# Attention over sorted histories on one core: the second layer and what follows it one tick earlier

## The chip, the cores and the metric

One of the eight cores of one Trainium2 chip runs the whole kernel. The metric is the device time of one execution, in microseconds, the median of several runs.

## What is computed

512 rows, each with a history of 200 items of which about half are masked out, are scored against the row's own item by a small network; the histories are pooled by a softmax of the scores, and a three-layer network with batch normalisation runs on the pooled rows. The reference, cut:

```
cur  = concat([mat_table[mid], cat_table[cat]])
hist = concat([mat_table[historical_mid], cat_table[historical_cat]])
comb = concat([cur_e, hist, cur_e - hist, cur_e * hist], axis=2)
h = sigmoid(comb @ lau_w1 + lau_b1)
h = sigmoid(h @ lau_w2 + lau_b2)
aw = (h @ lau_w3 + lau_b3)[..., 0]
scores = softmax(where(mask == 1, aw, NEG), axis=-1) * maskf
lau = einsum('bt,bte->be', scores, hist)
x = concat([user, cur, lau, hmean])
x = leaky_relu(bn(bn(x) @ mlp_w1 + mlp_b1)); x = leaky_relu(bn(x @ mlp_w2 + mlp_b2))
out = x @ mlp_w3 + mlp_b3
```

## The kernel before

**Setup.** The kept items of each row are packed to the front of its history, the rows are ranked by length and dealt out to 32 *units*. A unit holds 16 rows in four *quarters* of four rows (`a` 0 to 3), and thirteen *tiles* of 128 history items: four for quarter 0, three for each other (`SORTED.tiles`). There are 128 quarters, numbered `q` = 4 n + a for unit n. (`GENERAL` is the plan for histories that don't fit; these inputs take `SORTED`.)

**One quarter.** What is done to a quarter, with the line of the kernel before:

1. GpSimd (POOL) gathers rows of the tables into `hist`, one indirect DMA for 128 rows (`gather`, L510). `mat_table` rows are all gathered, 13 DMAs a unit; of the category rows only a part, 5 a unit in units 0 to 27 and 7 in units 28 to 31. The others are made on TensorE.
2. *Categories* (L727): 16 matmuls (8 in quarters 0 and 1 of the late units) of one-hot matrices, which VectorE makes (L1242), with a bfloat16 split of the table; VectorE adds the parts into `hist` (L1214, semaphore `cats_taken`).
3. *Turns* (L694): three or four transposes of `hist` tiles into the bank `ps_hist`; ScalarE copies them to `hist_t` (L946, `hist_taken`).
4. *First layer* (L666): for each half m of the 256 outputs four matmuls, one for each row, with that row's own weights `w_row` from VectorE (L1275), into the banks `ps_z1[0][m]`; ScalarE's tanh of the half into `t1` (L935, four instructions a half, `t1_ready` counts halves).
5. *Second layer* (L714): two matmuls, one for each half of `t1`, summed in `ps_z2`; one tanh into `t2` (L955).
6. *Scores* (L678): four matmuls into 32 partitions each of `ps_soft`.
7. Once per unit: mask and minimum on VectorE (L1258, L1265), Exp on ScalarE (L961), sum, scaling and transpose to `weights` on VectorE (L1221 to L1232), *pooling* on TensorE (L705, 13 matmuls into 32 partitions each), a copy on ScalarE (L967), the *flip* (L721) and a copy to `pooled_t` (L1286).

float32 matmuls stand in the profile twice each, as two passes.

**What sets the order.** Nothing schedules at run time. `walk` calls `tick(t)` for t = 0 to 127 and for `LAG` = 6 more ticks, on each of TensorE, ScalarE and VectorE, with the same t; `then(t)` adds setup work to the first 24 ticks. In tick t an engine does for quarter t - lag each of its operations, `t.ago(lag)`. Each engine runs its list in order, and semaphores alone tie the engines. On TensorE a tick is: first layer (lag 2), scores (4), turns (1), pooling (8, where that quarter is a quarter 0), second layer (3), flip (9), categories (0). Its wait for `t1_ready` stands once, ahead of both halves of the second layer. GpSimd isn't in the ticks: it gathers unit after unit, and waits only for a free slot of the ring of four units (`pooled`) and for the indices that ScalarE copies (`copy_idx`).

**The end.** `mlp1` starts the final network on TensorE between the last ticks, and `hold` issues a few matmuls whose result nobody reads. Both stand at fixed ticks: `mlp1(0,(0,))` two ticks after the last quarter, six matmul passes and three `hold` matmuls at the tick of the last scores, ahead of the last pooling.

Of the kernel before, what the change touches and what calls it, by code (L numbers as in the profile page):

```python
# [14 lines left out]
P = 128  # L15
# [13 lines left out]
LAG = 6  # L29
# [82 lines left out]
def rec_kernel(nc, r_uid, r_mid, r_cat, r_historical_mid, r_historical_cat, r_mask, user_table,  # L112
# [10 lines left out]
    with ctx:  # L123
# [526 lines left out]
        def tensor_loop(pe, plan):  # L650
# [4 lines left out]
            def tick(t):  # L655
                z = t.ago(2)
                if z.within:

                    wait(pe, hist_taken, z.q + 1)
                    wait(pe, w_row_ready, z.q + 1)  # L660
                    for m in range(M1):
                        wait(pe, t1_ready, M1 * (z.q - 1) + m + 1)
                        at = 0
                        for g in range(G):
                            first, width = plan.windows[z.a][g]
                            last = pe.matmul(ps_z1[0][m][:, at:at + width], w_row[:, z.two, g, m * P:(m + 1) * P],  # L666
                                             hist_t[:, z.pair, g, first:first + width], start=True, stop=True)
                            at += width
                        last.then_inc(z1_done, 1)
                z = t.ago(4)  # L670
# [12 lines left out]
                if isinstance(t.q, int) and t.q == quarters + 3:  # L683
# [5 lines left out]
                z = t.ago(1)  # L689
                if z.within:  # L690
                    wait(pe, gathered[z.slot][z.a], z.arrived())
                    wait(pe, cats_taken, z.q + 1)
                    for k, u in enumerate(plan.tiles[z.a]):
                        last = pe.transpose(ps_hist[:, k * P:(k + 1) * P], hist[:, z.slot, u, :], ident[:, :])  # L694
                    last.then_inc(hist_flipped, 1)
                z = t.ago(8)
# [35 lines left out]
                if isinstance(t.q, int) and t.q == quarters + 2:  # L732
# [174 lines left out]
        def scalar_loop(act, plan):  # L907
# [14 lines left out]
            def tick(t):  # L922
                if isinstance(t.q, int) and t.q == 5:
                    std(act, 0, 2, 1)
                z = t.ago(2)
                if z.within:
# [13 lines left out]
                z = t.ago(1)  # L940
                if z.within:

                    wait(act, hist_flipped, z.q + 1)
                    wait(act, z1_done, M1 * (z.q - z.a - 4 * (plan.pairs - 1)))
                    tiles = plan.tiles[z.a]
                    act.activation(hist_t[:, z.pair, :, W * tiles.start:W * tiles.stop].rearrange(  # L946
                        "p g (u c) -> p u g c", c=W),
                        ps_hist[:, 0:P * len(tiles)].rearrange("p (u g c) -> p u g c", g=G, c=W),
                        ACT.Copy).then_inc(hist_taken, 1)
                z = t.ago(3)  # L950
                if z.within:
                    wait(act, z2_done, z.q + 1)
                    wait(act, scores_done, z.q - 1)
                    total = sum(w for _, w in plan.windows[z.a])
                    act.activation(t2[:, z.two, 0:total], ps_z2[:, 0:total], ACT.Tanh, bias=z2_bias[:, :],  # L955
                                   scale=0.25).then_inc(t2_ready, 1)
                z = t.ago(7)
                if z.a == 0 and z.within:
                    wait(act, neg_scores_ready, z.n + 1)
                    wait(act, weights_ready, z.n)  # L960
                    act.activation(exps[:, 0:per_unit * W], neg_scores[:, 0:per_unit * W], ACT.Exp, scale=-1.0,  # L961
                                   bias=neg_max[:, :], accum_out=exp_sum[:, :]).then_inc(exps_ready, 1)
                z = t.ago(8)
                if z.a == 0 and z.within:
                    wait(act, pooled, z.n + 1)
                    wait(act, rows_flipped, z.n)
                    act.activation(pooled_rows[:, :], pool_rows, ACT.Copy).then_inc(rows_ready, 1)  # L967
                    after = t.ago(8 - 4 * plan.ring)
                    if not isinstance(after.q, int) or after.within:
                        copy_idx(after)  # L970
# [21 lines left out]
            def then(t):  # L992
# [10 lines left out]
                if plan.halves == 1 and t == SPREAD[0] + 1:  # L1003
                    act.wait_ge(slots_turned, 4)

# [195 lines left out]
        def vector_loop(dve, plan):  # L1201
# [5 lines left out]
            def tick(t):  # L1207
# [9 lines left out]
                z = t.ago(8)  # L1217
# [34 lines left out]
                if plan.halves == 1 and t.q == 4 * units + 2:  # L1252
# [3 lines left out]
                z = t.ago(7)  # L1256
# [22 lines left out]
                z = t.ago(9)  # L1279
# [216 lines left out]
```

## Time and profile before

| what | value |
|---|---|
| runs, median (lowest to highest) | 828.19 us (828.02 to 828.47), 3 runs |
| profiled execution, own time | 825.26 us |
| its span | 823.5 us |
| TensorE busy (matmuls) | 783.3 us, 95% |
| TensorE weight loads busy | 618.2 us, 75% |
| VectorE busy | 630.1 us, 77% |
| GpSimd busy | 587.4 us, 71% |
| ScalarE busy | 446.8 us, 54% |
| mean granted TensorE clock | 0.995 |

The span is the profiled time from the first to the last instruction; the run's own time is 1.8 us more. A "busy" TensorE says little by itself, since matmuls overlap and their ends are modelled, so the starts of successive groups of instructions are read instead: the distance from the first start of a group to the first start of the next is what the group took from the engine.

### The profile page before, as it was taken

What the parts mean: (1) busy time and instruction counts of PE and PEld (TensorE: products, weight loads), DVE (VectorE), ACT (ScalarE), POOL (GpSimd) and SP (SyncE); (2) the same over time, 40 slices, a digit from 0 to 9 for tenths busy, and PEclk for the clock granted to TensorE, in tenths of its full rate; (3) what the DMA queues carried; (4) which work ended last, traced back from release to release, by engine and by line L of the source; (5) the groups of instructions that cost most, each with busy time, mean ns of one, the idle gap of its engine ahead of it and who ended that gap; (6) DMA issues with size and microseconds to landing.
All of it is one profiled execution on the core that took longest, in us unless ns stands there. A gap on an engine that the chain in (4) does not pass through costs nothing.

```text
span 823.5 us, 20536 instructions
## 1 busy us (share of the span) xinstructions
PE 783.3 (95%) x7295; PEld 618.2 (75%) x7297; DVE 630.1 (77%) x2152; ACT 446.8 (54%) x1477; POOL 587.4 (71%) x684
## 2 busy tenths in 40 slices
PE   3489999999999999999999999999999999999997
PEld 2257777787878878878888788888887887788743
DVE  6599999857777777777787877777777777777645
ACT  5236555536555556555555655555556556665622
POOL 6577777777777777777777777777777777777401
PEclk9999999999999999999999999999999999999998
DMA  7233233323543333233333323233633232232100
GB/s 175 40 43 39 39 40 40 39 35 37 36 45 39 41 39 38 37 36 39 39 41 39 42 40 39 40 36 34 37 42 40 40 41 40 41 40 28 20 1 0
DMA packets 44434, 32.89 MB, mean 40 GB/s; under 512 B 16922, under 2 KB 33958, under 8 KB 44326
## 3 DMA queue, kind: packets, MB, share of 16 engines
q0 software_dynamic: 19072, 19.57, 26.4%
q1 hardware_dynamic: 25110, 11.53, 5.7%
q8 instruction: 61, 1.00, 0.5%
q14 instruction: 47, 0.39, 0.2%
q10 hardware_dynamic: 144, 0.41, 0.2%
HBM read 31.33 MB, written 0.14 MB: 38 GB/s over the span
## 4 chain that ended last, share of the span: by engine, by line
POOL 68%; issue 22%; PE 5%; DVE 3%; DMA 1%; ACT 1%; SPq 0%; POOLq 0%; DVEq 0%
POOL hist L510 67%; PE ps_z L625 1%; PE ps_z L714 1%; PE ps_z L666 1%; DMA tok_raw<-in_r_historical_cat 1%; DVE bn_raw L1085 0%; DMA hist<-in_L_rec_mat_table,idx_ring 0%; PE ps_z L642 0%; PE ps_hist L727 0%; ACT mask_term L1029 0%; DVE key L1168 0%; DVE shift L1173 0%; PE ps_soft L795 0%; DVE moving L1167 0%; PE ps_pool L705 0%
## 5 line engine op out<-in xcount | busy, mean ns | idle before, releaser
L510 POOL DMA_INDIRECT hist<-in_L_rec_mat_table,idx_ring x416 | 400.2, 962 | 132.4 <-issue 126.5
L935 ACT ACTIVATE t<-ps_z,z_bias 128x102 f32<-128x102 f32 (+12 forms) x1024 | 258.3, 364 | 194.0 <-PE ps_z L666 194.0
L666 PE MATMUL ps_z<-hist_t,w_row 128*128 128x102 f32 (+12 forms) x2048 | 250.7, 276 | 1.3 <-DVE w_row L1275 0.9
L666 PEld LDWEIGHTS ps_z<-hist_t,w_row 128*128 128x128 f32 x2048 | 238.8, 192 | 2.7 <-issue 2.4
L1242 DVE TENSOR_SCALAR one_hot<-cat_rows,cat_id 125x256 bf16<-125x256 f16 (+1 forms) x1024 | 214.0, 298 | 4.2 <-DMA cat_rows<-cat_slots 4.2
L1275 DVE SCALAR_TENSOR_TENSOR w_row<-w_raw,cur_t,ps_z 128x256 f32<-128x256 f32 x512 | 210.8, 472 | 0.0
L714 PE MATMUL ps_z<-t,w_sb 128*128 128x403 f32 (+3 forms) x512 | 203.4, 520 | 0.0
L727 PEld LDWEIGHTS ps_hist<-cat_part,one_hot 125*128 125x128 bf16 x1984 | 167.9, 99 | 47.2 <-issue 42.4
L510 POOL DMA_INDIRECT hist<-in_L_rec_cat_table,idx_ring x168 | 162.1, 965 | 51.2 <-issue 51.2
L727 PE MATMUL ps_hist<-cat_part,one_hot 125*128 125x192 bf16 x1984 | 184.9, 246 | 6.0 <-ACT hist_t L946 3.1
L1214 DVE TENSOR_REDUCE hist<-ps_hist 128x128 f32<-128x384 f32 (+1 forms) x128 | 69.6, 544 | 112.2 <-PE ps_hist L727 111.9
L955 ACT ACTIVATE t<-ps_z,z_bias 128x462 f32<-128x462 f32 (+3 forms) x128 | 78.0, 609 | 121.4 <-PE ps_z L714 121.4
L714 PEld LDWEIGHTS ps_z<-t,w_sb 128*128 128x128 f32 x512 | 87.1, 190 | 47.2 <-issue 29.4
L694 PE MATMUL ps_hist<-ident,hist 128*128 128x128 f32 x416 | 73.3, 289 | 0.8 <-DVE hist L1214 0.4
L946 ACT ACTIVATE hist_t<-ps_hist 128x384 f32<-128x384 f32 (+1 forms) x128 | 72.5, 566 | 0.1
L694 PEld LDWEIGHTS ps_hist<-ident,hist 128*128 128x128 f32 x416 | 43.3, 141 | 21.9 <-issue 16.5
L678 PE MATMUL ps_soft<-t,w_alt 128*32 128x102 f32 (+12 forms) x1024 | 49.7, 265 | 0.5 <-ACT t L955 0.5
L705 PE MATMUL ps_pool<-hist,weights 128*32 128x128 f32 x832 | 33.8, 276 | 3.1 <-DVE weights L1232 3.0
L705 PEld LDWEIGHTS ps_pool<-hist,weights 128*32 128x32 f32 x832 | 25.4, 109 | 9.0 <-issue 9.0
L678 PEld LDWEIGHTS ps_soft<-t,w_alt 128*32 128x32 f32 x1024 | 20.2, 108 | 14.1 <-ACT t L955 1.4
L1265 DVE CUSTOM_DVE_ANT_0 neg_scores<-ps_soft,mask_term 128x416 f32<-128x416 f32 x32 | 18.9, 592 | 12.9 <-DVE mask_term L1258 7.0
L1286 DVE COPY pooled_t<-ps_pool 128x16 f32<-128x16 f32 x64 | 8.5, 180 | 25.0 <-PE ps_pool L721 25.0
(174 smaller groups left out, 365.0 us busy)
## 6 DMA issues: line engine op xcount, KB each, us to landing
cat_rows<-cat_slots SPq DMA_DIRECT2D x31, 250.0 KB
hist<-in_L_rec_mat_table,idx_ring POOLq DMA_INDIRECT x416, 3.4
hist<-in_L_rec_cat_table,idx_ring POOLq DMA_INDIRECT x168, 2.4
mw<-in_L_rec_mlp_w SPq DMA_DIRECT2D x1, 768.0 KB, 5.7
w_raw<-in_L_rec_lau_w SPq DMA_DIRECT2D x1, 512.0 KB, 5.7
mw<-in_L_rec_mlp_w SPq DMA_DIRECT2D x1, 512.0 KB, 6.7
tok_raw<-in_r_mask ACTq DMA_DIRECT2D x1, 400.0 KB, 3.2
tok_raw<-in_r_historical_mid SPq DMA_DIRECT2D x1, 400.0 KB, 4.1
```

The costliest lines, as they stand in the source:

```text
L510: pool.indirect_dma_start(dst, None, table[:, :], bass.IndirectOffsetOnAxis(idx, axis=0)).then_inc(done, 16)
L666: last = pe.matmul(ps_z1[0][m][:, at:at + width], w_row[:, z.two, g, m * P:(m + 1) * P], hist_t[:, z.pair, g, first:first + width], start= ...
L678: last = pe.matmul(ps_soft[W * g:W * (g + 1), first:first + width], w3_alt[:, :, :].rearrange("p i x -> p (i x)"), t2[:, z.two, at:at + wi ...
L694: last = pe.transpose(ps_hist[:, k * P:(k + 1) * P], hist[:, z.slot, u, :], ident[:, :])
L714: last = pe.matmul(ps_z2[:, 0:total], w2_sb[:, m, :], t1[:, z.two, m, 0:total], start=(m == 0), stop=(m == M1 - 1))
L727: last = pe.matmul(ps_hist[:, u * 3 * E:(u + 1) * 3 * E], one_hot[:, t.two, chunk, u * P:(u + 1) * P], cat_part[:, chunk, :, :].rearrange( ...
L935: last = act.activation(t1[:, z.two, m, at:at + width], ps_z1[0][m][:, at:at + width], ACT.Tanh, scale=0.5, bias=z1_bias[:, m, bass.ds(z.r ...
L946: act.activation(hist_t[:, z.pair, :, W * tiles.start:W * tiles.stop].rearrange("p g (u c) -> p u g c", c=W), ps_hist[:, 0:P * len(tiles)] ...
L955: act.activation(t2[:, z.two, 0:total], ps_z2[:, 0:total], ACT.Tanh, bias=z2_bias[:, :], scale=0.25).then_inc(t2_ready, 1)
L1214: dve.tensor_reduce(hist[:, z.slot, last - count:last, E:D], ps_hist[:, 0:count * 3 * E].rearrange("p (u a e) -> p u e a", a=3, e=E), AX.X ...
L1242: last = dve.tensor_scalar(one_hot[:, t.two, chunk, 0:count * P].rearrange("p (k g c) -> p k g c", g=G, c=W), cats, cat_id[0:KP, chunk:chu ...
L1275: last = dve.scalar_tensor_tensor(out=w_row[:, z.two, g, :], in0=w_prod, scalar=cur_t[:, bass.ds(z.row(g), 1)], in1=ps_base[:, 0:H1], op0= ...
```

## The change

`LAG` goes from 6 to 5. The operations keep their work; their lags and their places in a tick change. On TensorE the list of a tick is now: turns (lag 1), scores (3), pooling (7), second layer (2), flip (8), categories (0), first layer (1). The wait for `t1_ready` stands ahead of each half of the second layer. ScalarE's list follows: copy of the turns (1), second tanh (2), Exp (6), pooled rows (7), indices, first tanh (1). On VectorE the softmax steps move by one tick. The fixed places of `mlp1` and `hold` move with the last quarter. The index copy of unit 8 is issued in `then`, where its table is known to be ready. The diff, cut (the ScalarE and VectorE parts are the same kind of move):

```diff
-LAG = 6
+LAG = 5
 ...
             def tick(t):
-                z = t.ago(2)
+                z = t.ago(1)
                 if z.within:
-
-                    wait(pe, hist_taken, z.q + 1)
-                    wait(pe, w_row_ready, z.q + 1)
-                    for m in range(M1):
-                        wait(pe, t1_ready, M1 * (z.q - 1) + m + 1)
-                        ...
-                        last.then_inc(z1_done, 1)
-                z = t.ago(4)
+                    wait(pe, gathered[z.slot][z.a], z.arrived())
+                    wait(pe, cats_taken, z.q + 1)
+                    for k, u in enumerate(plan.tiles[z.a]):
+                        last = pe.transpose(ps_hist[:, k * P:(k + 1) * P], hist[:, z.slot, u, :], ident[:, :])
+                    last.then_inc(hist_flipped, 1)
+                z = t.ago(3)
 ...
-                z = t.ago(8)
+                z = t.ago(7)
                 if z.a == 0 and z.within:
 ...
-                z = t.ago(3)
+                z = t.ago(2)
                 if z.within:
-                    wait(pe, t1_ready, M1 * (z.q + 1))
                     wait(pe, t2_ready, z.q)
                     total = sum(w for _, w in plan.windows[z.a])
                     for m in range(M1):
+
+                        wait(pe, t1_ready, M1 * z.q + m + 1)
                         last = pe.matmul(ps_z2[:, 0:total], w2_sb[:, m, :], t1[:, z.two, m, 0:total],
 ...
-                z = t.ago(9)
+                z = t.ago(8)
 ...
-                if isinstance(t.q, int) and t.q == quarters + 2:
+                z = t.ago(1)
+                if z.within:
+
+                    wait(pe, hist_taken, z.q + 1)
+                    wait(pe, w_row_ready, z.q + 1)
+                    for m in range(M1):
+                        wait(pe, t1_ready, M1 * (z.q - 1) + m + 1)
+                        ...
+                        last.then_inc(z1_done, 1)
+                if isinstance(t.q, int) and t.q == quarters + 1:
 ...
-                z = t.ago(8)
+                z = t.ago(7)
                 if z.a == 0 and z.within:
                     wait(dve, exps_ready, z.n + 1)
 ...
-                z = t.ago(7)
+                z = t.ago(6)
                 if z.a == 0 and z.within:
                     dve.tensor_scalar(mask_term[:, 0:width], slot_level[:, 0:width],
 ...
+                    copy_idx(At(plan, 0, 4 * SINCE[1]))
```

TensorE between the categories of one tick and the next, in the tick with a pooling (the last such: it pools unit 30; `ps_z` from `t` is the second layer, `ps_soft` the scores). Before:

```order
L678 MATMUL ps_soft<-t,w_alt 32x126
L678 MATMUL ps_soft<-t,w_alt 32x114
L678 MATMUL ps_soft<-t,w_alt 32x112
L678 MATMUL ps_soft<-t,w_alt 32x110
L694 MATMUL ps_hist<-ident,hist 128x128 x3
L705 MATMUL ps_pool<-hist,weights 32x128 x13
L714 MATMUL ps_z<-t,w_sb 128x378 x2
```

With the change:

```order
L661 MATMUL ps_hist<-ident,hist 128x128 x3
L671 MATMUL ps_soft<-t,w_alt 32x126
L671 MATMUL ps_soft<-t,w_alt 32x114
L671 MATMUL ps_soft<-t,w_alt 32x112
L671 MATMUL ps_soft<-t,w_alt 32x110
L691 MATMUL ps_pool<-hist,weights 32x128 x13
L701 MATMUL ps_z<-t,w_sb 128x378 x2
```

The turns now stand ahead of the scores, so scores and pooling are neighbours. The first layer (not shown) stands ahead of each piece in both kernels: counted from the categories, it has not moved. The second layer has: its quarter is now the one whose first layer has just been issued, where before it was the quarter ahead of that.

ScalarE from the copy of the last quarter's turns to the last Exp. Before:

```order
L946 ACTIVATE hist_t<-ps_hist 128x3x4x32
L955 ACTIVATE t<-ps_z,z_bias 128x378
L967 ACTIVATE pooled_rows<-ps_pool 128x128
L935 ACTIVATE t<-ps_z_0_0,z_bias 128x102
L935 ACTIVATE t<-ps_z_0_0,z_bias 128x106 x2
L935 ACTIVATE t<-ps_z_0_0,z_bias 128x107
L935 ACTIVATE t<-ps_z_0_1,z_bias 128x102
L935 ACTIVATE t<-ps_z_0_1,z_bias 128x106 x2
L935 ACTIVATE t<-ps_z_0_1,z_bias 128x107
L955 ACTIVATE t<-ps_z,z_bias 128x403
L955 ACTIVATE t<-ps_z,z_bias 128x421
L961 ACTIVATE exps,exp_sum<-neg_scores,neg_max 128x416
```

With the change:

```order
L932 ACTIVATE hist_t<-ps_hist 128x3x4x32
L941 ACTIVATE t<-ps_z,z_bias 128x403
L968 ACTIVATE t<-ps_z_0_0,z_bias 128x102
L968 ACTIVATE t<-ps_z_0_0,z_bias 128x106 x2
L968 ACTIVATE t<-ps_z_0_0,z_bias 128x107
L968 ACTIVATE t<-ps_z_0_1,z_bias 128x102
L968 ACTIVATE t<-ps_z_0_1,z_bias 128x106 x2
L968 ACTIVATE t<-ps_z_0_1,z_bias 128x107
L941 ACTIVATE t<-ps_z,z_bias 128x421
L947 ACTIVATE exps,exp_sum<-neg_scores,neg_max 128x416
```

When the last turns are copied, one second tanh (378 columns, quarter 125) and the copy of unit 30's pooled rows are already done, which before stood behind that copy.

## Rows read from the trace of the kernel before

**Rows 1.** The page: busy time, and the chain that ended last by engine.

```profile
PE 783.3 (95%) x7295; PEld 618.2 (75%) x7297; DVE 630.1 (77%) x2152; ACT 446.8 (54%) x1477; POOL 587.4 (71%) x684
...
POOL 68%; issue 22%; PE 5%; DVE 3%; DMA 1%; ACT 1%; SPq 0%; POOLq 0%; DVEq 0%
```

**Rows 2.** Busy time by stretch: from:to length, PE, PEld, DVE, ACT, POOL, clock.

```profile
50.00:100.00 50.00, 45.79 (x418) 37.62 (x419) 47.95 (x145) 29.28 (x90) 38.73 (x38) 1.00 0.29 37
...
400.00:500.00 100.00, 100.00 (x959) 81.81 (x957) 76.97 (x270) 57.74 (x197) 75.93 (x80) 1.00 0.32 38
```

**Rows 3.** TensorE in order of time, ticks 61 to 64: start, us, operation, count.

```profile
403.55 1.52 PE L714 MATMUL ps_z<-t,w_sb 128*128 128x403 f32 x4
404.90 0.30 PE L721 MATMUL ps_pool<-stack,pooled_rows 128*128 128x32 f32 x2
...
411.70 1.95 PE L666 MATMUL ps_z<-hist_t,w_row 128*128 128x91 f32 x16
...
413.90 0.55 PE L694 MATMUL ps_hist<-ident,hist 128*128 128x128 f32 x3
414.28 1.72 PE L714 MATMUL ps_z<-t,w_sb 128*128 128x462 f32 x4
415.83 1.49 PE L727 MATMUL ps_hist<-cat_part,one_hot 125*128 125x192 bf16 x16
417.16 1.96 PE L666 MATMUL ps_z<-hist_t,w_row 128*128 128x97 f32 x16
419.04 0.40 PE L678 MATMUL ps_soft<-t,w_alt 128*32 128x126 f32 x8
419.38 0.55 PE L694 MATMUL ps_hist<-ident,hist 128*128 128x128 f32 x3
419.85 1.06 PE L705 MATMUL ps_pool<-hist,weights 128*32 128x128 f32 x26
420.84 1.54 PE L714 MATMUL ps_z<-t,w_sb 128*128 128x378 f32 x4
422.22 1.49 PE L727 MATMUL ps_hist<-cat_part,one_hot 125*128 125x192 bf16 x16
```

**Rows 4.** GpSimd in order of time: the first and the last of 584 gathers into hist.

```profile
34.27 0.96 POOL L510 DMA_INDIRECT hist<-in_L_rec_mat_table,idx_ring  x1 [5.93 <-ACT idx_ring L918]
773.20 0.94 POOL L510 DMA_INDIRECT hist<-in_L_rec_mat_table,idx_ring  x1 [0.30 <-issue]
```

**Rows 5.** Waits, 226 to 228 us: who <- for what: us, times, longest.

```profile
PE ps_hist L694 <- DMA hist<-in_L_rec_mat_table,idx_ring: 0.3, 1, 0.3
```

**Rows 6.** Waits, 761 to 780 us: the one for a transfer.

```profile
PEld ps_hist L694 <- DMA hist<-in_L_rec_mat_table,idx_ring: 0.4, 1, 0.4
```

**Rows 7.** TensorE in order of time, the end of the ticks.

```profile
766.46 0.55 PE L694 MATMUL ps_hist<-ident,hist 128*128 128x128 f32 x3
...
782.26 1.62 PE L714 MATMUL ps_z<-t,w_sb 128*128 128x403 f32 x4
783.72 0.30 PE L721 MATMUL ps_pool<-stack,pooled_rows 128*128 128x32 f32 x2
...
786.49 1.12 PE L625 MATMUL ps_z<-x,mw 64*128 64x512 f32 x2
787.54 0.39 PE L678 MATMUL ps_soft<-t,w_alt 128*32 128x102 f32 x8
```

**Rows 8.** VectorE in order of time: weights in two ticks, and w_row of tick 63.

```profile
161.18 0.61 DVE L1232 STREAM_TRANSPOSE weights<-exps 128x416 f32<-128x416 f32 x1
...
415.18 1.65 DVE L1275 SCALAR_TENSOR_TENSOR w_row<-w_raw,cur_t,ps_z 128x256 f32<-128x256 f32 x4
...
418.95 0.61 DVE L1232 STREAM_TRANSPOSE weights<-exps 128x416 f32<-128x416 f32 x1
```

**Rows 9.** TensorE in order of time: the last pooling that waited over 1 us.

```profile
161.94 1.03 PE L705 MATMUL ps_pool<-hist,weights 128*32 128x128 f32 x26 [1.15 <-DVE weights L1232]
```

**Rows 10.** ScalarE in order of time: the first tanh of quarter 62.

```profile
418.32 2.00 ACT L935 ACTIVATE t<-ps_z,z_bias 128x97 f32<-128x97 f32 x8 [1.01 <-PE ps_z L666]
```

More of the change, by code:

```diff
@@ L682, in tick @@
                     last.then_inc(scores_done, 1)
-                if isinstance(t.q, int) and t.q == quarters + 3:
+                if isinstance(t.q, int) and t.q == quarters + 2:
                     mlp1(pe, 0, (1,))
@@ L688, in tick @@
                     hold(pe, ps_hist, 3)
[L689 to L695, printed above, removed]
-                z = t.ago(8)
+                z = t.ago(7)
                 if z.a == 0 and z.within:
@@ L731, in tick @@
                     last.then_inc(cats_done, 1)
-                if isinstance(t.q, int) and t.q == quarters + 2:
+                z = t.ago(1)
[4 more added lines that the diff above has]
+                        wait(pe, t1_ready, M1 * (z.q - 1) + m + 1)
+                        at = 0
+                        for g in range(G):
+                            first, width = plan.windows[z.a][g]
+                            last = pe.matmul(ps_z1[0][m][:, at:at + width], w_row[:, z.two, g, m * P:(m + 1) * P],
+                                             hist_t[:, z.pair, g, first:first + width], start=True, stop=True)
+                            at += width
+                        last.then_inc(z1_done, 1)
+                if isinstance(t.q, int) and t.q == quarters + 1:
                     pe.wait_ge(x0_ready, 2)
@@ L924, in tick @@
                     std(act, 0, 2, 1)
-                z = t.ago(2)
+                z = t.ago(1)
+                if z.within:
+                    wait(act, hist_flipped, z.q + 1)
+                    wait(act, z1_done, M1 * (z.q - z.a - 4 * (plan.pairs - 1)))
+                    tiles = plan.tiles[z.a]
+                    act.activation(hist_t[:, z.pair, :, W * tiles.start:W * tiles.stop].rearrange(
+                        "p g (u c) -> p u g c", c=W),
+                        ps_hist[:, 0:P * len(tiles)].rearrange("p (u g c) -> p u g c", g=G, c=W),
+                        ACT.Copy).then_inc(hist_taken, 1)
+                z = t.ago(2)
+                if z.within:
+                    wait(act, z2_done, z.q + 1)
+                    wait(act, scores_done, z.q - 1)
+                    total = sum(w for _, w in plan.windows[z.a])
+                    act.activation(t2[:, z.two, 0:total], ps_z2[:, 0:total], ACT.Tanh, bias=z2_bias[:, :],
+                                   scale=0.25).then_inc(t2_ready, 1)
+                z = t.ago(6)
+                if z.a == 0 and z.within:
+                    wait(act, neg_scores_ready, z.n + 1)
+                    wait(act, weights_ready, z.n)
+                    act.activation(exps[:, 0:per_unit * W], neg_scores[:, 0:per_unit * W], ACT.Exp, scale=-1.0,
+                                   bias=neg_max[:, :], accum_out=exp_sum[:, :]).then_inc(exps_ready, 1)
+                z = t.ago(7)
+                if z.a == 0 and z.within:
+                    wait(act, pooled, z.n + 1)
+                    wait(act, rows_flipped, z.n)
+                    act.activation(pooled_rows[:, :], pool_rows, ACT.Copy).then_inc(rows_ready, 1)
+                    after = t.ago(7 - 4 * plan.ring)
+                    if plan.halves == 2 or after.within and after.n != SINCE[1]:
+                        copy_idx(after)
+                z = t.ago(1)
                 if z.within:
@@ L939, in tick @@
                         last.then_inc(t1_ready, 1)
[L940 to L956, printed above, removed]
-                z = t.ago(7)
[L958 to L962, printed above, removed]
-                z = t.ago(8)
[L964 to L970, printed above, removed]
             if plan.halves == 1:
@@ L1216, in tick @@
                                       AX.X, ALU.add).then_inc(cats_taken, 1)
-                z = t.ago(8)
+                z = t.ago(7)
                 if z.a == 0 and z.within:
@@ L1251, in tick @@
                     norm_inputs(dve, own_chain, 0, [user_t[:, :], cur_t[:, :]])
-                if plan.halves == 1 and t.q == 4 * units + 2:
+                if plan.halves == 1 and t.q == 4 * units + 1:
                     dve.wait_ge(pooled_taken, units - 1)
                     pooled_moments(dve, own_chain, 0)
-                z = t.ago(7)
+                z = t.ago(6)
                 if z.a == 0 and z.within:
@@ L1278, in tick @@
                     last.then_inc(w_row_ready, 1)
-                z = t.ago(9)
+                z = t.ago(8)
                 if z.a == 0 and z.within:
```

6 lines of the change are left out of this document (removed).

## The prediction

> **What bounds the kernel now.** The page gives TensorE 95% of the span, but also says that the chain that ended last runs 68% over POOL [rows 1]: two candidates, so both are followed through the run. The stretches show two regimes: until 100 us VectorE is busy 47.95 of 50 us, and from 400 to 500 us TensorE 100 of 100, VectorE and GpSimd about three quarters [rows 2]. That a busy TensorE is a full one is read from starts. In the tick that begins at 411.70 and the one at 417.16 each group starts where the one before can at the earliest: first layer 1.88 us for 16 passes, scores 0.34, turns 0.38, second layer 1.55 for 462 columns, categories 1.33 [rows 3]. There is no hole for a wait. So TensorE sets the pace, 5.2 to 6.4 us a tick.
>
> GpSimd never waits either: 584 gathers from 34.27 to 774.14 us are 1.27 us each, with 0.3 of "issue" before each [rows 4]. It is ahead of TensorE, and the change gives it nothing to wait for or to skip, so 774.14 is fixed. Two places show where its transfers bind: the turns of quarter 29 at 226.9 us wait 0.3 us for a landing [rows 5], those of quarter 125 at 766.46 wait for one too [rows 6]. After the first place TensorE falls behind GpSimd, in the last four units, where more is gathered and less is made, GpSimd falls behind TensorE. **Between these two marks the time is given by transfers; a faster TensorE would only wait longer at 766.46, a slower one pushes that mark out.** The gain can only come from what is left to do after it.
>
> **What moves on TensorE.** Both kernels have the first layer right behind the categories; that it stands at the end of a tick is a name. From there the order was scores, turns, (pooling), second layer of the quarter before; it is turns, scores, (pooling), second layer of the quarter whose first layer has just run. No matmul is added or removed.
>
> *The ordinary tick, three of four.* The switch from full-width matmuls to those of 32 outputs costs a gap: turns to pooling take 0.47 where turns to second layer take 0.38 [rows 3], so 0.09 to 0.10. One full pass of the first layer is (1.88 - 0.10)/16 = 0.11. Turns behind the first layer have no switch ahead: 3 x 0.11 = 0.33 for 0.38, minus 0.05. The second layer behind the scores pays for its first weight load: 783.72 - 782.26 = 1.46 for 403 columns at the end, where it does stand behind scores [rows 7], against 404.90 - 403.55 = 1.35 behind turns [rows 3], plus 0.10. Sum plus 0.05 a tick, 0.15 a unit.
>
> *The tick with a pooling.* Scores and pooling become neighbours, so two switches go. Counted from the start of the first layer, C = 417.16, pooling starts at 2.69 [rows 3]. Without waits it could start at 1.78 + 0.33 + 0.10 + 0.25 = C + 2.46 (scores 0.34 less the switch behind them, an estimate from these rows). But the weights end at 418.95 + 0.61 = C + 2.40 [rows 8], and a pooling that waits starts 161.94 - 161.79 = 0.15 after their end [rows 9, 8]: C + 2.55. This gives 0.14 a unit back. The second layer behind pooling is unchanged.
>
> By the Trainium skill ("TensorEngine Tiling (Array Packing)", section Tiling Modes) changing the tiling mode drains the TensorE. The rule taken alone would give only the two switches, 0.19 us a unit and some 6 us in all; the rows above show what stands against it.
>
> So the steady unit changes by 0.15 - 0.14 = **+0.01 us**. Over the 24 units between the marks that is 0.24 us; the wait at 766.46 is 0.2 to 0.4 us. I take it as covered.
>
> *New waits.* The second half of the second layer now needs a tanh of the same tick. Quarter 62: the first layer's last pass ends at 419.04 - 0.10 = 418.94 = T, the eighth tanh at 418.32 + 2.00 = 420.32 = T + 1.38 [rows 10]; with the 0.15 of above it may start at T + 1.53. TensorE comes there at 0.33 + 0.10 + 0.31 + 0.10 + 2 x 0.34 = T + 1.52. It fits, with nothing to spare. For the 462 columns it is as tight, for 421 there is one more turn ahead, and for 378 the pooling; so two ticks a unit are tight. Behind the waiting matmul stand the categories and the next first layer, which ScalarE waits for: a delay there is a delay of the tick. The tick with the mask is new company for `w_row`: it ends at 416.83, 5.13 after its C = 411.70 [rows 8, 3], and the first layer needs it at about C + 5.5, so 0.2 us remain with the latency. Turns wait for `cats_taken`, which comes 1 us earlier. ScalarE copies turns after the tanh, by about T + 1.9; categories need them at T + 2.2. These cost nothing while those margins hold.
>
> *The start.* TensorE now has a second layer, about 1.35 us, done one tick earlier. In the first 100 us VectorE sets the pace [rows 2], so this fits into TensorE's waits. At the turns of quarter 29 it has that much less left to do, and is there at about the same time as before.
>
> **The end, from 766.46 [rows 7].** All durations are those above, with 1.79 for a first layer without switch.
> - Tick 126: 0.33 + 0.10 + 0.31 + 0.10 + 1.55 + 1.32 = 3.71, so C = 770.17; first layer to 771.96.
> - Tick 127: pooling at C + 2.55 = 772.72, 0.99, second layer 1.38, categories 1.32: 776.41; first layer to 778.20. The last landing isn't late for the turns here: its gather ends at 774.14.
> - Tick 128: 0.33 + 0.10 + 0.31 + 0.10 + 1.35, flip 0.14: 780.53; first layer of quarter 127 to 782.32.
> - Tick 129: scores 0.41, half of the second layer 0.10 + 0.71: 783.54; the other half waits for tanh, 782.32 + 1.41 + 0.15 = 783.88, a new hole of 0.34; to 784.59. `mlp1` 787.54 - 786.49 = 1.05 [rows 7]: the last scores at 785.64.
>
> Before, they start at 787.54. **1.90 us earlier.** From there the same work follows: the passes of `mlp1` and `hold` stand between the last scores and the last pooling in both, and the chain over VectorE, Exp and weights is no longer than before. This is the moved second layer (1.4) and 0.5 of changed holes.
>
> Sum against the profiled execution: 825.26 - 1.9 = 823.4. The median of the runs is 2.9 us above that execution, and I take the same step: 828.19 - 1.9 = 826.3; with 0.1 for the uncertain 0.24, **826.4**. A measurement of this kernel can tell about 0.2% from no change, 1.66 us, and the forecast stands just beyond it.
>
> **Rivals.**
> 1. *The tight tanh.* If the way from the eighth tanh to the matmul is 0.15 longer than taken, 48 tight ticks between the marks lose 0.15 each, 7.2 us; less 1.9 that is 5.3 slower, 833.5; at 0.10 it is 2.9 slower, 831.1. It turns at 0.04. For it: the margin is 0.01. Against it: the latency is read, 0.15, and tanh times in this trace repeat to 0.01. A mild form, 0.03 to 0.05 per tight tick, gives 827.7 to 828.6: no change.
> 2. *The start gives nothing.* If TensorE's early waits grow by what it has done ahead (setup work of VectorE falls on another tick relative to the softmax steps), it reaches quarter 29 up to 1.35 late, and all later marks with it: 827.4 to 827.9. For it: the weights are already late there, 1.15 us in tick 20 [rows 9]. Against it: the mark of rows 5 has 0.3 of wait to give.
> 3. *The switches are worth what the rule says and the landings move too.* The landing at 226.9 is a single late one; if it comes earlier or the gathers pack closer, TensorE's own pace counts in part: 823.5 to 825.5. For it: nothing but that such a late landing need not repeat. Against it: 774.14 stays.
>
> **How the numbers follow.** The forecast has 0.52, with a range of its own of 825.7 to 827.1: 0.42 beyond the bound on the fast side, 0.10 within it. Rival 1 has 0.24, half mild (same) and half slower. Rival 2 has 0.18: 0.13 same, 0.05 slower where it meets part of rival 1. Rival 3 has 0.06, faster. So faster 0.48, same 0.35, slower 0.17. The range is 825.2 to 830.0: it leaves out most of rival 3 and the upper part of rival 1, about 0.15.
>
> **What would show it.** Starts of turns in successive units in the middle of the run 22.65 to 22.70 us apart as before; pooling 2.55 behind the first layer; second layer 1.45 behind scores and no wait for `t1` over 0.05 us; the turns of quarter 125 at about 766.5 still waiting for a transfer; the last scores at about 785.6 instead of 787.54. Units of 22.8 us and waits of L701 for ScalarE would prove rival 1; a first mark well after 226.9 with units of 22.67 rival 2. I am wrong if TensorE stands idle for ScalarE or VectorE in more than one tick a unit, or if the turns of quarter 125 start without a wait and later than 767.

## The result, and the profile after the change

The changed kernel takes **834.0 us** (median of 7 runs, 831.3 to 836.8) beside 828.6 (828.0 to 829.2) for the kernel before: ratio 1.0068, 95% interval 1.0049 to 1.0086. It is 0.7% slower. The forecast was 826.4 with a range of 825.2 to 830.0, and a chance of 0.17 for slower. The profiled execution has a span of 832.2 us for 823.5, 8.7 more. The medians lie 5.4 apart because the profiled execution of the kernel before, 825.26 us, is 3.3 faster than its median here, while that of the changed kernel is its median. What the other executions of the kernel before lose, no trace shows. The sections below account for the 8.7.

The page of the changed kernel, busy time and the chain that ended last:

```profile
PE 787.1 (95%) x7295; PEld 612.2 (74%) x7297; DVE 631.1 (76%) x2152; ACT 447.6 (54%) x1477; POOL 588.6 (71%) x684
...
PE 83%; DVE 4%; issue 1%; POOL 0%; ACT 0%; DVEq 0%; ACTq 0%
```

Busy times have hardly moved, but the chain, before 68% POOL [rows 1], is now 83% TensorE. TensorE is now so late that after 100 us it waits for no transfer. Where it became late is read from the stretches [rows 2]:

```profile
50.00:100.00 50.00, 42.20 (x359) 32.74 (x358) 42.89 (x128) 26.72 (x80) 38.47 (x38) 0.97 0.29 36
400.00:500.00 100.00, 100.00 (x975) 80.56 (x974) 77.86 (x273) 57.57 (x198) 75.91 (x80) 1.00 0.35 40
```

From 400 to 500 us TensorE is as full as before. From 50 to 100 us it is busy 3.6 us less, VectorE 5.1 less: both wait for something. The start of the turns, quarter by quarter, places it (us, read from TensorE's rows in order of time; the last column is the start of the last scores):

| kernel | quarter 0 | 20 | 24 | 120 | 125 | last scores |
|---|---|---|---|---|---|---|
| before | 48.67 | 171.75 | 198.38 | 740.04 | 766.46 | 787.54 |
| changed | 47.74 | 177.32 | 209.78 | 750.73 | 776.96 | 796.28 |

From quarter 0 to 20 the changed kernel loses 6.5 us, from 20 to 24 another 5.8. From there to quarter 120 it gains 0.7, and from quarter 125 to the last scores 1.8. Everything is lost in the first 24 ticks, those that have setup work (`then`) behind them.

**First place: ticks 2 to 4.** Waits from 45 to 98 us (who <- for what: us, times, longest), TensorE in order of time, and ScalarE in order of time:

```profile
PE ps_z L757 <- ACT perm_t L1001: 5.1, 3, 1.8
```

```profile
60.05 0.66 PE L757 MATMUL ps_z<-ident,perm 128*128 128x128 f32 x4 [1.64 <-ACT perm_t L1001]
...
63.99 1.96 PE L729 MATMUL ps_z<-hist_t,w_row 128*128 128x97 f32 x16
67.68 0.66 PE L757 MATMUL ps_z<-ident,perm 128*128 128x128 f32 x4 [1.74 <-ACT perm_t L1001]
68.17 0.49 PE L661 MATMUL ps_hist<-ident,hist 128*128 128x128 f32 x3
68.60 0.37 PE L671 MATMUL ps_soft<-t,w_alt 128*32 128x91 f32 x8
68.90 3.06 PE L701 MATMUL ps_z<-t,w_sb 128*128 128x403 f32 x4
71.75 1.73 PE L714 MATMUL ps_hist<-cat_part,one_hot 125*128 125x192 bf16 x16
73.32 1.96 PE L729 MATMUL ps_z<-hist_t,w_row 128*128 128x102 f32 x16
```

```profile
65.15 2.00 ACT L968 ACTIVATE t<-ps_z,z_bias 128x97 f32<-128x97 f32 x8 [1.71 <-PE ps_z L729]
66.98 0.65 ACT L1001 ACTIVATE perm_t<-ps_z 128x512 bf16<-128x512 f32 x1
```

`then` of tick t has TensorE transpose a piece of the permutation (L757) into a bank that ScalarE must have emptied in its own `then` of the same tick (L1001). Before, the last ScalarE work of a tick was the second tanh. Now it is the first tanh (L968), which waits for the first layer, the *last* matmuls of TensorE's tick. So the copy starts at 66.98, after eight tanh, and all that TensorE has left to do stands behind its wait for it. Three such waits (1.64 and 1.74 above, 1.77 at 77.05) come to 5.1 us; before there was none. Then comes the clock: the second layer of 403 columns takes 71.75 - 68.90 = 2.85 us, where it takes 1.46 behind scores [rows 7]. Stretches with the granted clock (the number behind POOL's, here 0.51 and 0.50; 1.00 is 2.4 GHz, 0.50 is 1.2 GHz):

```profile
68.80:72.20 3.40, 3.40 (x15) 1.76 (x8) 2.20 (x4) 0.60 (x2) 2.79 (x3) 0.51 0.32 32
...
184.90:191.70 6.80, 5.62 (x22) 3.04 (x23) 5.17 (x17) 1.30 (x3) 5.28 (x6) 0.50 0.32 40
```

**Second place: ticks 20 to 22.** ScalarE, VectorE and TensorE of the changed kernel, each in order of time:

```profile
182.22 2.09 ACT L968 ACTIVATE t<-ps_z,z_bias 128x126 f32<-128x126 f32 x8 [1.67 <-PE ps_z L729]
184.16 0.62 ACT L905 ACTIVATE cat_small<-ps_z 128x64 f16<-128x64 f32 x4
```

```profile
173.88 1.65 DVE L1278 SCALAR_TENSOR_TENSOR w_row<-w_raw,cur_t,ps_z 128x256 f32<-128x256 f32 x4
184.88 0.62 DVE L1202 STREAM_TRANSPOSE turned<-ps_z 128x416 f32<-128x416 f32 x1 [9.35 <-ACT cat_small L905]
185.41 0.52 DVE L1217 TENSOR_REDUCE hist<-ps_hist 128x128 f32<-128x384 f32 x1
```

```profile
181.06 1.96 PE L729 MATMUL ps_z<-hist_t,w_row 128*128 128x126 f32 x16
186.08 0.87 PE L661 MATMUL ps_hist<-ident,hist 128*128 128x128 f32 x3 [3.06 <-DVE hist L1217]
186.88 0.58 PE L671 MATMUL ps_soft<-t,w_alt 128*32 128x102 f32 x8
187.40 3.45 PE L701 MATMUL ps_z<-t,w_sb 128*128 128x462 f32 x4
190.64 2.01 PE L714 MATMUL ps_hist<-cat_part,one_hot 125*128 125x192 bf16 x16
192.49 1.95 PE L729 MATMUL ps_z<-hist_t,w_row 128*128 128x91 f32 x16
```

Here three engines make a chain. The spread matmuls are done at 177.3, but ScalarE's copies of them (`cat_small`, L905) again stand behind the first tanh. VectorE's transpose into `turned` waits for the copies, 9.35 us, and behind it in VectorE's queue stands the reduce that the next turns need. TensorE waits 3.06 us, and its clock is half for 6.8. The kernel before has the copy at 174.29 and VectorE's wait is 0.75:

```profile
174.29 0.56 ACT L904 ACTIVATE cat_small<-ps_z 128x64 f16<-128x64 f32 x4
```

```profile
174.95 0.62 DVE L1199 STREAM_TRANSPOSE turned<-ps_z 128x416 f32<-128x416 f32 x1 [0.75 <-ACT cat_small L904]
```

The Trainium skill ("PSUM — Partial Sum Buffer", section Engine vs sequencer instructions) says that the queues of ScalarE, VectorE and GpSimd are strictly first in, first out. The trace agrees: VectorE's reduce starts at 185.41, right behind the transpose, though the categories that it reads were done at about 181.1, when the next first layer started.

**Steady units.** TensorE from 411 to 436 us (compare [rows 3]):

```profile
411.98 1.96 PE L729 MATMUL ps_z<-hist_t,w_row 128*128 128x102 f32 x16
...
422.98 1.95 PE L729 MATMUL ps_z<-hist_t,w_row 128*128 128x91 f32 x16
424.77 0.49 PE L661 MATMUL ps_hist<-ident,hist 128*128 128x128 f32 x3
425.19 0.40 PE L671 MATMUL ps_soft<-t,w_alt 128*32 128x126 f32 x8
425.53 1.03 PE L691 MATMUL ps_pool<-hist,weights 128*32 128x128 f32 x26
...
431.71 1.64 PE L701 MATMUL ps_z<-t,w_sb 128*128 128x403 f32 x4
433.18 0.30 PE L708 MATMUL ps_pool<-stack,pooled_rows 128*128 128x32 f32 x2
...
434.64 1.62 PE L729 MATMUL ps_z<-hist_t,w_row 128*128 128x102 f32 x13
```

One unit is 434.64 - 411.98 = 22.66 us. Pooling starts 425.53 - 422.98 = 2.55 behind the start of the first layer, and the second layer behind scores takes 1.47, both as forecast.

### The profile page after: what moved, and what is told of

Its sections match the earlier page's. It is cut to its first block, busy times and chain, and to the rows that moved or that the text cites. A ratio compares the mean times of both kernels' runs of the same rounds, so it can differ in the third digit from the quotient of the medians.

```text
span 832.2 us, 20536 instructions
## 1 busy us (share of the span) xinstructions
PE 787.1 (95%) x7295; PEld 612.2 (74%) x7297; DVE 631.1 (76%) x2152; ACT 447.6 (54%) x1477; POOL 588.6 (71%) x684
## 4 chain that ended last, share of the span: by engine, by line
PE 83%; DVE 4%; issue 1%; POOL 0%; ACT 0%; DVEq 0%; ACTq 0%
PE ps_z L729 25%; PE ps_z L701 23%; PE ps_hist L714 18%; PE ps_hist L661 5%; PE ps_soft L671 4%; PE ps_pool L691 4%; PE ps_z L625 1%; PE ps_z L642 1%; DVE w_row L1278 1%; DVE one_hot L1245 1%; PE ps_pool L708 1%; DVE bn_raw L1088 0%; DVE weights L1235 0%; DVE shift L1176 0%; DVE exps L1231 0%
## 5 line engine op out<-in xcount | busy, mean ns | idle before, releaser
L968 ACT ACTIVATE t<-ps_z,z_bias 128x102 f32<-128x102 f32 (+12 forms) x1024 | 258.3, 364 | 186.7 <-PE ps_z L729 186.7
L701 PE MATMUL ps_z<-t,w_sb 128*128 128x403 f32 (+3 forms) x512 | 216.6, 546 | 0.1
L701 PEld LDWEIGHTS ps_z<-t,w_sb 128*128 128x128 f32 x512 | 82.6, 190 | 68.7 <-ACT t L968 35.6
L661 PE MATMUL ps_hist<-ident,hist 128*128 128x128 f32 x416 | 67.0, 275 | 3.9 <-DVE hist L1217 3.6
L661 PEld LDWEIGHTS ps_hist<-ident,hist 128*128 128x128 f32 x416 | 49.5, 148 | 5.8 <-issue 5.1
```

The costliest lines, as they stand in the source:

```text
L968: last = act.activation(t1[:, z.two, m, at:at + width], ps_z1[0][m][:, at:at + width], ACT.Tanh, scale=0.5, bias=z1_bias[:, m, bass.ds(z.r ...
```

## The experiments

Two theories stood at first: the copies behind the first tanh cause the loss, or the shifted softmax steps and the tight tanh do. All times are medians. The kernel before ran beside each, and the ratio to it is what is compared, since its own median moved from 827.6 to 828.9 between the chips and hours. The ratio stands with its 95% interval; it is not exactly the quotient of the two medians, from which it differs by up to 0.001.

### Both copies ahead of the first tanh

```diff
@@ ScalarE, tick(t), ahead of the first tanh @@
+                if isinstance(t.q, int) and 2 <= t.q <= 5:
+                    act.wait_ge(perm_turned, t.q - 1)
+                    act.activation(perm_t[:, t.q - 2, :], ps_slots[:, :], ACT.Copy).then_inc(perm_taken, 1)
+                if plan.halves == 1 and isinstance(t.q, int) and t.q == SPREAD[1] + 1:
+                    act.wait_ge(slots_spread, 3)
+                    take_cats(act, plan, 1, ps_slots)
@@ ScalarE, then(t) @@
-                if 2 <= t <= 5:
...
-                if plan.halves == 1 and t == SPREAD[1] + 1:
...
```

> The changed kernel with two kinds of ScalarE setup copies (perm_t in ticks 2 to 5, cat_small in tick 21) taken from behind the first tanh of their tick to ahead of it. Theory (the loss comes from the copies that now stand behind the first tanh): the 11 us lost by quarter 24 come back but for at most 1, the turns of quarter 24 start within 1 us of where they did before the change, no wait for perm_t or cat_small over 0.3 us is left, the transfers bind at quarter 29 and 125 again, and the time is that of the prediction, 826.4 us, between 825.5 and 828. Rival (the loss comes from the softmax steps or the first layer itself having moved by a tick at the start, the copies only absorb the idle time): 832 to 834 us.

Measured: 827.6 us, ratio 0.9983 (0.9970 to 0.9996). From quarter 0 to 24 it takes 150.5 us, before 149.7, changed 162.0: the loss is gone but for 0.8. As the theory has it, TensorE waits for a transfer again, 1.2 us at quarter 125, though not at quarter 29:

```profile
767.61 0.55 PE L661 MATMUL ps_hist<-ident,hist 128*128 128x128 f32 x3 [1.20 <-DMA hist<-in_L_rec_mat_table,idx_ring]
```

### One copy at a time

The same edit for the `perm_t` copies alone, and for the `cat_small` copies alone.

> Only the perm_t copies of ticks 2 to 5 go ahead of the first tanh. Theory: of the 11 us at quarter 24 the 7 us that arise by quarter 6 go, the 4 to 5 at quarters 20 to 22 stay; turns of quarter 24 about 4 us after where they were before the change. Of that the transfers' slack absorbs nothing, 834 - 7 = about 827.5 if all 7 us count, up to 831 if the later waits grow in their place. Rival (the granted clock falls at 69 us for another reason): the clock falls there all the same and the gain is under 3 us.

> Only the cat_small copies of tick 21 go ahead of the first tanh. Theory: the turns of quarters 21 and 22 no longer wait 3 us for hist behind the transposes of turned, the granted clock doesn't fall at 185 us, the 7 us of the start stay: 834 - 4.5 = 829.5 us (829 to 830.5). Rival (the half clock at 185 us is the cause by itself, from the spread matmuls of tick 20): no change, 833 to 835.

Measured: 829.0 us, ratio 1.0002 (0.9988 to 1.0017), with `perm_t` alone; 830.3, ratio 1.0012 (1.0000 to 1.0023), with `cat_small` alone. Against 1.0068 the first brings 5.5 us, the second 4.6. In the traces the parts separate cleanly. From quarter 0 to 20 and from 20 to 24: 123.0 and 32.8 with `perm_t` mended, 128.9 and 26.7 with `cat_small` mended (before 123.1 and 26.6, changed 129.6 and 32.5). Together they bring 7.0 us and not 10.1. With both mended TensorE reaches the transfers and waits for them, but the one such wait in the profiled execution is 1.20 us (and that execution, 824.7 us, is the fastest of its twelve): where the rest of the 3.1 goes is not shown.

### The setup work late in the kernel before

```diff
@@ TensorE behind the first layer, ScalarE behind the first tanh @@
+                if isinstance(t.q, int) and 1 <= t.q <= 24:
+                    then(t.q - 1)
-            walk(pe, plan, tick, then)
+            walk(pe, plan, tick)
-            walk(act, plan, tick, then)
+            walk(act, plan, tick)
```

> The kernel before, with the setup work of TensorE and ScalarE (all that follows a tick) taken behind the first layer and the first tanh of the next tick, the order between them that the change brings, and nothing else of the change. Theory: it loses by quarter 24 what the changed kernel loses, 10 to 11 us, has no gain at the end, and is not caught up by the transfers: 834 to 837 us. If only the place of the copies on ScalarE counts together with the moved second layer, it loses less: 829 to 832. Rival (the setup's place is innocent): 828.2 to 829.

Measured: 837.9 us, ratio 1.0114 (1.0088 to 1.0140), 9.4 us lost. From quarter 0 to 24 it takes 161.3 us, the changed kernel 162.0. The first layer and the first tanh ahead of the setup work, on TensorE and ScalarE together, are by themselves enough for the loss; this run doesn't part the two engines, the runs with ScalarE's copies moved do. By the ratios this kernel is 3.8 us slower than the changed one. It lacks the gain at the end (21.09 us from the turns of quarter 125 to the last scores, for 19.32), which explains 1.8 of that; the rest stays open.

### The transposes into `turned` one tick later

```diff
-                    if t == SPREAD[kind] + 1:
+                    if t == SPREAD[kind] + 1 + kind:
```

> The changed kernel, ScalarE untouched: only VectorE's transposes into turned, which wait for cat_small, go one tick later (tick 22), so that nothing is queued behind their wait. Theory (the second loss is not the late copy itself but what stands behind the waiting transposes on VectorE, the reduce and the weights of the next first layer): the turns of quarters 21 and 22 lose their 3 us wait and the clock does not fall at 185 us, as with the copies moved on ScalarE: ratio to the kernel before 1.000 to 1.002, so 828 to 829.5 us. Rival (TensorE waits for cat_small or for the transposes in another place, in front of the spread matmuls of tick 22): ratio 1.005 to 1.009.

Measured: 829.4 us, ratio 1.0008 (0.9999 to 1.0016). The copy on ScalarE is as late as ever, and yet the second loss is gone (26.6 us from quarter 20 to 24). It was what stood behind the waiting instruction that cost.

### Filled waits

```diff
@@ TensorE, then(t), ahead of the wait for perm_taken in ticks 2 to 4 @@
+                        for _ in range(2):
+                            pe.matmul(ps_pool[:, :], ident[:, :], perm[:, 0, :], start=True, stop=True)
@@ TensorE, tick 22, ahead of the turns @@
+                        for _ in range(3):
+                            pe.matmul(ps_pool[:, :], ident[:, :], perm[:, 0, :], start=True, stop=True)
```

> The changed kernel with matmuls whose result nobody reads put into TensorE's waits: two of 512 columns ahead of the wait for perm_t in ticks 2, 3 and 4, three ahead of the turns of tick 22. The waits stay as long, only TensorE is busy in them. This separates the wait from the clock. Theory (the half clock follows the waits, and costs by itself 1.7 us of 3.4 at 69 us and about 2.8 of 6.8 at 185 us): the clock stays at 1.00 in both places, quarter 24 is 7 us late instead of 11.4, 834 - 4.5 = 829.5 us (828.5 to 831). Rival (the clock falls for other reasons, or what it costs is given back by shorter waits): 833 to 835 and the clock as before the fill.

Measured: 830.8 us, ratio 1.0048 (1.0027 to 1.0069). The same two stretches, now with the fill:

```profile
68.00:76.00 8.00, 8.00 (x57) 5.51 (x57) 6.98 (x22) 3.88 (x14) 6.17 (x7) 1.00 0.31 34
...
184.00:192.00 8.00, 7.11 (x49) 4.42 (x48) 6.42 (x22) 2.92 (x12) 6.15 (x7) 1.00 0.30 35
```

The clock stays at 2.4 GHz, and from quarter 0 to 24 the trace shows 157.5 us instead of 162.0, the 4.5 expected. Part of this may be chance. Quarter 0 started 2.6 us later in this execution, and the two other executions with the first place unmended and a late quarter 0 (50.85 with `cat_small` mended, 50.02 with the transposes moved) took 128.9 and 128.7 to quarter 20 and not 129.6; beside these the fill gives 3.6 to 3.9. So of the 12.3 us lost by quarter 24, 3.6 to 4.5 are the clock and 7.8 to 8.7 the waits (1.1 to 1.3 of them that of the normalisation, below). The medians show 1.7 us less than the changed kernel, and the intervals overlap: in the medians the gain is not shown.

### The normalisation away from the mask

```diff
-                if isinstance(t.q, int) and t.q == 6:
+                if isinstance(t.q, int) and t.q == 8:
                     dve.wait_ge(loaded_mlp, LOADED_MLP)
                     norm_inputs(dve, own_chain, 0, [user_t[:, :], cur_t[:, :]])
```

> The mended kernel (copies ahead of the first tanh) with VectorE's normalisation of the user and own rows moved from tick 6 to tick 8, away from the mask and the minimum, which the change brought into tick 6. Theory: the first layer of tick 6 no longer waits 1.3 us, quarter 8 is at most 0.3 us late instead of 1.4, the turns of quarter 29 then wait for their transfer 0.7 us longer, and the time gains at most 0.7: 826.9 to 827.6. Rival (TensorE alone binds in the mended kernel): it gains the 0.7 in full at every mark, 826.8.

> The same kernel as mend_norm, once more beside the kernel before, since it is the version to keep and since its neighbour with the shift to unit 29 gave runs in two groups (823.9 to 825.8 and 828.2 to 830.5). Theory (copies mended and normalisation moved gives about 0.27% and it holds): ratio 0.996 to 0.9985. Rival (that ratio was chance, the gain at the end is lost again to late transfers in most executions): ratio 0.999 to 1.001, like mend_late.

Measured: 825.3 us, ratio 0.9973 (0.9962 to 0.9985), and the second time 826.2, ratio 0.9980 (0.9968 to 0.9992). Both lie below the kernel before, by some 2 us: this is the version to keep. From quarter 0 to 24 it takes 149.3 and 149.5 us, a little less than before the change. With the copies alone mended, the first layer of tick 6 waited 1.31 us while VectorE, which did the normalisation first, finished `w_row` at 83.25:

```profile
83.35 2.00 PE L729 MATMUL ps_z<-hist_t,w_row 128*128 128x91 f32 x16 [1.31 <-issue]
```

With the normalisation in tick 8 it starts at 81.83 without a wait, and quarter 24 comes 1.3 and 1.1 us sooner after quarter 0. The longer wait for a transfer at quarter 29 that was expected did not come: neither profiled execution waits there. Whether it beats the version with the copies alone (0.9983) the intervals don't tell.

### One wait for both halves

```diff
+                    wait(pe, t1_ready, M1 * (z.q + 1))
                     for m in range(M1):
-                        wait(pe, t1_ready, M1 * z.q + m + 1)
```

> The mended kernel with one wait for both tanh halves ahead of the second layer, as before the change, instead of one ahead of each half. It prices the split and shows how tight the tanh is. By the prediction's numbers the second layer starts 0.84 us after the end T of the first layer and the eighth tanh lets it start at T + 1.53: plus 0.69 in two ticks a unit, 0.58 in the one with four turns, nothing in the one with pooling: 32 x 1.96 = 63 us, 890 us. If the way from tanh to matmul is longer than taken, more: each 0.1 us adds 9.6 us. Rival (ScalarE is far ahead, the split is worth nothing): 828.

Measured: 884.3 us, ratio 1.0688 (1.0672 to 1.0705). TensorE in one unit:

```profile
422.62 1.62 PE L700 MATMUL ps_z<-t,w_sb 128*128 128x403 f32 x4 [0.62 <-ACT t L973]
...
428.78 1.68 PE L700 MATMUL ps_z<-t,w_sb 128*128 128x421 f32 x4 [0.53 <-ACT t L973]
...
434.93 1.82 PE L700 MATMUL ps_z<-t,w_sb 128*128 128x462 f32 x4 [0.70 <-ACT t L973]
```

Counted from its first layer, the second layer starts 0.69 later than in the mended kernel in the first of these ticks, 0.60 in the second and 0.77 in the third: 2.06 a unit for 1.96. The tight tanh was sized rightly, and the wait split in two halves is worth some 58 us by the ratios. That is less than 32 x 2.06 = 66, since the start hides part of it: from quarter 0 to 24, six units, only 6.2 us are lost for 12.4.

### Scores ahead of the turns

The block of the scores (`t.ago(3)`) stands ahead of that of the turns (`t.ago(1)`) on TensorE, in the mended kernel.

> The mended kernel with the scores ahead of the turns on TensorE, as in the kernel before, so that scores and pooling are no neighbours. By the prediction's terms an ordinary tick would be 0.05 shorter but then has to wait for the eighth tanh, so it stays, and the tick with a pooling is 0.14 longer: 32 x 0.14 = 4.5 us, less what the transfers hide, 830 to 832 us. Rival (switches and neighbours cost nothing, or the two orders even out): 827 to 828.

Measured: 827.4 us, ratio 1.0003 (0.9991 to 1.0016), below the 830 to 832 expected. TensorE in the tick with a pooling:

```profile
412.83 1.95 PE L729 MATMUL ps_z<-hist_t,w_row 128*128 128x91 f32 x16
414.71 0.40 PE L664 MATMUL ps_soft<-t,w_alt 128*32 128x126 f32 x8
415.04 0.55 PE L674 MATMUL ps_hist<-ident,hist 128*128 128x128 f32 x3
415.52 1.06 PE L691 MATMUL ps_pool<-hist,weights 128*32 128x128 f32 x26
...
419.21 1.96 PE L729 MATMUL ps_z<-hist_t,w_row 128*128 128x97 f32 x16
```

The tick is 6.38 us; with the turns first it is 6.22 (0.16 more, 0.14 said). The unit is 22.77 instead of 22.66. My 4.5 us wrongly counted all 32 units: the pace counts only between the marks, 24 x 0.11 = 2.6, and the transfer waits at the end hide part of it. Ordinary ticks give the difference back.

The Trainium skill ("TensorEngine Tiling (Array Packing)", section Tiling Modes) says that a change of tiling mode drains the TensorE, and gives no price. Taken alone, with the 0.19 that the prediction's rows give for the two switches saved, the rule is nearly right for that tick, where the trace gives 0.16, and too large for the unit, where it gives 0.11.

### Two category tiles less to gather

```diff
-LATE = 28
+LATE = 29
```

> The kernel with the copies mended and the normalisation in tick 8, in which in addition the units that gather two category tiles more and make two fewer begin at 29 and not at 28: GpSimd is 2 x 1.27 = 2.5 us earlier at the end, TensorE has 2 x 0.66 = 1.3 us more. Theory (at the end this kernel waits for transfers, 2.4 us in the profiled run, and after the wait its clock was half for a while): TensorE no longer waits at quarters 124 and 125, the time gains 0.5 to 2 us: ratio to the kernel before 0.995 to 0.997, 823.5 to 825.5. Rival (TensorE binds by itself, the landing is late only in single executions): plus 1.3 us, ratio 0.999.

> The same shift from unit 28 to 29 in the kernel before. There TensorE waits 0.4 us at quarter 125, so it has little to win: theory plus 1.3 less 0.4, ratio 1.001, 828.5 to 829.5. Rival (the transfers bind the kernel before too, the change at its start and end gives nothing): ratio 0.998 or less.

Measured: 828.3 us, ratio 0.9986 (0.9970 to 1.0003), in the mended kernel with the normalisation moved; 828.2, ratio 1.0003 (0.9990 to 1.0015), in the kernel before. Neither can be told from no change, and the first is no better than without the edit. In its profiled execution the waits at quarters 124 and 125 are gone, as the theory has it, but it waits 1.73 us for the transfer at quarter 29, where the same kernel without the edit had no wait. The edit doesn't touch that place. Which of the marks binds differs from one execution to the next, and one profiled execution can't tell more.

## Why the prediction was wrong

- **The start** is the step that failed. "TensorE now has a second layer, about 1.35 us, done one tick earlier. [...] so this fits into TensorE's waits." I looked there at the operations of `tick` and passed over those of `then`, to which the description of the kernel gives one sentence. Cost taken: nothing; measured: 12.3 us from quarter 0 to 24, 7.8 to 8.7 of it waits and 3.6 to 4.5 the clock. TensorE so came to quarter 125 at 776.96 without a wait, which the prediction had named as a sign of being wrong. The rule that I applied in the steady ticks (what is queued behind a waiting instruction, and who waits for that) was not applied to ScalarE's setup copies. That they now stand behind the first tanh follows from ScalarE's new list, which ends with it, and from `then`, which comes after the list.
- **Rival 2** named the place, setup work meeting the softmax steps. That part exists: mask and minimum now share tick 6 with the normalisation, and the first layer waits 1.3 us there. It cost 1.1 to 1.3 us at quarter 24, inside the 1.35 allowed. The sign named for this rival also came, units of 22.66 and a late first mark. But the copies were not in it: the turns of quarter 29 start at 237.92 and not at 226.91, so its bound was eight times too low.
- **Rival 1** gave 833.5, almost the measured time, by a mechanism that did not happen: between 100 and 760 us no matmul of TensorE shows a wait for a tanh (weight loads of the second layer do, 83 times and at most 0.5 us, while the matmuls ahead of them still run). A number that fits is no evidence for its story; the units of 22.66 us and the starts at quarters 20 and 24 are.
- **What moves on TensorE** held: 22.66 us a unit, pooling 2.55 behind the first layer, second layer 1.47 behind scores. From quarter 24 to 120 the change gained 0.7 us, where I had 0.24 lost; 0.3 of this is the transfer wait at quarter 29, which the changed kernel doesn't have.
- **The end** held. From the turns of quarter 125 to the last scores: 21.08 before, 19.18 forecast, 19.32 changed, 19.36 with the copies mended. With the normalisation moved as well it was 19.32 in the second profiled execution and 21.05 in the first, where the clock fell behind waits for transfers (last section): there the gain at the end was lost again.
- **The marks.** Once the start was mended, the forecast came true as a ratio: 826.4 to 828.19 is 0.9978, and measured were 0.9983 with the copies alone, 0.9973 and 0.9980 with the normalisation moved as well. The story of the transfers held only in part. In the second profiled execution of the version to keep, the turns of quarter 125 start at 766.27 (766.46 said), the last scores at 785.59 (785.64 said), and the execution takes 823.31 us (823.4 said), but TensorE waits for no transfer there, and it is the fastest of eleven runs: that it fits so closely is luck. With the copies alone mended the mark binds, later than said, at 767.61, and in the first profiled execution of the version to keep at 768.77.
- **"774.14 is fixed"** was too strong. The last gather ends at 775.9 in the changed kernel, and at 776.2 and 773.5 in the two profiled executions of the version to keep, without a reason in the edits. Within one set of runs of a version with both copies mended, the lowest and the highest lie 0.2 to 0.8% apart.

The losses add up to the difference of the spans: start of quarter 0 -0.9, quarters 0 to 24 +12.3, 24 to 120 -0.7, 120 to 125 -0.2, from there to the last scores -1.8, together +8.7 (from the last scores on both take 35.9 to 36.0).

## What to carry to other kernels

When an operation moves in a software pipeline, list everything that follows it in *each* engine's queue, the one-off setup work included: copies of 0.6 us cost 6 us in each of two places because an instruction ahead of them now waits for the last thing of the tick. Place setup copies ahead of the operation that waits longest, and put an instruction that may wait behind those that others need. In the first ticks look for waits by name in the order of instructions, since averages over the run hide them.

## What the runs showed of the hardware

The clock was the surprise. After waits of 1.64 and 1.74 us in successive ticks the granted clock was half for 3.4 us, after one of 3.06 us for 6.8 us, and with matmuls in the same waits it stayed whole. It fell at the same place, behind the second of three waits of the same length, in the two other executions that keep those waits on TensorE as they were (0.55 for 3.4 us with `cat_small` mended; the transposes-moved kernel took 2.85 us for the same second layer). The same happened at a transfer: in the first profiled execution of the version to keep, TensorE waited 0.82 and 1.58 us for landings, and the clock then fell:

```profile
768.77 0.55 PE L661 MATMUL ps_hist<-ident,hist 128*128 128x128 f32 x3 [1.58 <-DMA hist<-in_L_rec_mat_table,idx_ring]
...
769.57 3.08 PE L701 MATMUL ps_z<-t,w_sb 128*128 128x462 f32 x4
```

```profile
769.60:773.00 3.40, 3.40 (x12) 1.60 (x9) 2.17 (x6) 0.56 (x2) 2.49 (x4) 0.55 0.28 19
```

It does not always follow: the third wait of the changed kernel, 1.77 us at 77.05, the one of 1.20 us at 767.61, and one of 1.73 us at 228.28 with the shift to unit 29 left it whole. So a wait in a full TensorE can cost twice. The fall of the clock at the transfer cost about the 1.8 us that the change gains at the end (21.05 us for 19.32). How often that happens in the runs without a profile stays open.
